# Two-layer cross-attention: the tail rebuilt, the seam between the layers reordered, the query bias moved to VectorE, the values product cut into quarters

### Which function is being tuned?

```python
def layer0(q, k, v, mask):                 # heads of 64
    qh, kh, vh = q @ Wq + bq, k @ Wk + bk, v @ Wv + bv      # split into heads
    attn = einsum('bqhd,bkhd->hbqk', qh, kh) * mask
    attn = exp(attn - max(attn)) * mask                     # max over everything
    attn = attn / (sum(attn, -1) + 1e-15)
    out = einsum('hbqk,bkhd->bqhd', attn, vh) @ Wo + bo
    return layernorm(out + q) * gamma + beta

def layer1(y, k, v):                       # heads of 32
    q, k, v = y @ Wq.T, k @ Wk.T, v @ Wv.T                  # split into heads
    attn = softmax(einsum('bhqd,bhkd->bhqk', q, k) / sqrt(32))
    ctx = einsum('bhqk,bhkd->bhqd', attn, v)
    return layernorm(y + ctx @ Wo.T + bo) * gamma1 + beta1
```

### What does the change do?

The value product of layer 0 writes a bank in four strips of 32 columns instead of two of 64. In the seam the loads of unnormalised results and of factors are issued in another order, the first output product takes its 16 matmuls with the high part before its 8 with the low part, the filler moves behind the first transposes, and the bias of layer 1's queries is computed by four multiply-and-sum instructions of VectorE during the first block of layer 0, from an extra load of 1 MB, rather than by 16 matmuls of TensorE. In the tail the sums of the last block come before its values; the reciprocals are spread by float32 matmuls without a split into high and low (both copies of the sum are added, hence the factor 0.5); factors, high and low parts are handled two chunks at a time; each of the four output tiles has a bank of its own and takes the high parts first; the work of block 6's output is placed earlier; and the final scaling and bias go to ScalarE and GpSimd, but for the last tile.

```diff
...
-        LAST_BANKS = [[*TQ_BANKS, *Z_BANKS], [*TQ_BANKS, *L_BANKS[0:2]]]
+        LAST_BANKS = [TQ_BANKS, L_BANKS[0:2]]
+        LAST_Z = [*Z_BANKS, *L_BANKS[2:4]]
+        def z_bank(i, n):
+            return LAST_Z[n] if i == NB - 1 else Z_BANKS[n % 2]
+        def pair_of(bank2):
+            return bank2[:].rearrange("p (c q) -> p c q", c=2)
...
+            sp.dma_start(wq1_nat, wq1_rows.rearrange("(c p) d -> p c d", p=P)).then_inc(rows_loaded, 16)
...
-            load_u(0, 0)
-            sp.wait_ge(rec_ready, 1)
-            store_r(0)
-            for n in range(1, QT):
-                load_u(0, n)
-            sp.wait_ge(r_stored, 16)
-            for n in range(QT):
+            def load_first(n):
                 for half in range(2):
                     sp.dma_start(r_first[half * DK0:(half + 1) * DK0, n, :],
                                  r_dram[0, n, half * C0:(half + 1) * C0, :].rearrange("r q -> (r q)")
                                  .partition_broadcast(DK0)).then_inc(first_loaded[n], 16)
+            load_u(0, 0)
+            sp.wait_ge(rec_ready, 1)
+            store_r(0)
+            load_u(0, 1)
+            sp.wait_ge(r_stored, 16)
+            load_first(0)
+            load_first(1)
+            for n in (2, 3):
+                load_u(0, n)
+                load_first(n)
...
-            store_last(0)
             store_half(NB - 2, 0)
-            store_last(1)
             store_half(NB - 2, 1)
-            store_last(2)
-            store_last(3)
+            for n in (0, 1, 3, 2):
+                store_last(n)
             sp.wait_ge(out_stored, 16 * (NB - 2 + 2 + QT))
...
-                    for a in range(HC0):
-                        h = HC0 * c + a
-                        last = nc.tensor.matmul(U_BANKS[c % 2][a * DK0:(a + 1) * DK0, :],
-                                                v0[:, b, h * DK0:(h + 1) * DK0], scores[:, h, :],
+                    for part in range(G):
+                        h, first = HC0 * c + part // 2, c * P + 32 * part
+                        last = nc.tensor.matmul(U_BANKS[c % 2][32 * part:32 * part + 32, :],
+                                                v0[:, b, first:first + 32], scores[:, h, :],
                                                 start=True, stop=True)
                     last.then_inc(u_psum_ready, 1)
                 if j == 0 and i > 0:
...
-            value_product(L_BANKS[0], wv1_sb, 0, 0).then_inc(kv1_psum_ready, 1)
+            def output_first():
+                pe.wait_ge(a0_hi_ready, 1)
+                pe.wait_ge(wo0_ready, 2)
+                pe.wait_ge(kv1_done, C1)
+                for c in range(C0):
+                    high = a_hi[:, 0, c * P:(c + 1) * P]
+                    nc.tensor.matmul(Z_BANKS[0][:], high, wo0_lo[:, c, :], start=(c == 0), stop=False)
+                    nc.tensor.matmul(Z_BANKS[0][:], high, wo0_hi[:, c, :], start=False, stop=False)
+                pe.wait_ge(a0_ready, 1)
+                for c in range(C0):
+                    last = nc.tensor.matmul(Z_BANKS[0][:], a_lo[:, 0, c * P:(c + 1) * P], wo0_hi[:, c, :],
+                                            start=False, stop=(c == C0 - 1))
+                last.then_inc(o0_ready, 1)
...
-            def query_bias(c):
-                for k in range(KC):
-                    last = nc.tensor.matmul(L_BANKS[2][:, c:c + 1], s_stage[:, k * E1 + c * P:k * E1 + (c + 1) * P],
-                                            b0_col[:, k:k + 1], start=(k == 0), stop=(k == KC - 1))
-                if c == C1 - 1:
-                    last.then_inc(bq1_psum_ready, 1)
...
             def spread_last(half, c):
-                pe.wait_ge(r1_ready, NB + half)
-                if half == 0 and c == 2:
+                if c == 0:
+                    pe.wait_ge(rec1_ready, NB + half)
+                    pe.wait_ge(*((den1_ready, NB) if half == 0 else (u1_saved, C1 * NB - 2)))
+                cols = slice(half * QB // 2, (half + 1) * QB // 2)
+                nc.tensor.matmul(pair_of(LAST_BANKS[half][c // 2])[:, c % 2, :], f(hs1[:, c, :]), den1[:, cols],
+                                 start=True, stop=True).then_inc(bc1_ready, 1)
+            def output_last(n):
+                i, half = NB - 1, n // 2
+                if n < 2:
                     pe.wait_ge(z1_ready, QT * (NB - 1))
-                if half == 1:
-                    pe.wait_ge(*((attn1_ready, C1 * (NB - 1) + c + 1) if c < 2 else (u1_saved, C1 * NB)))
-                cols = slice(half * QB // 2, (half + 1) * QB // 2)
-                nc.tensor.matmul(LAST_BANKS[half][c][:, cols], hs1[:, c, :], r1_split[:, cols],
-                                 start=True, stop=True).then_inc(bc1_ready, 1)
+                else:
+                    pe.wait_ge(u1_saved, C1 * NB)
+                for c in range(C1):
+                    if c % 2 == 0:
+                        pe.wait_ge(a1_hi_ready, C1 * (i + half) + c + 2)
+                    nc.tensor.matmul(LAST_Z[n][:], a1_hi[:, c, qcols(n)], wo1_lo[:, c, :], start=(c == 0), stop=False)
+                    nc.tensor.matmul(LAST_Z[n][:], a1_hi[:, c, qcols(n)], wo1_hi[:, c, :], start=False, stop=False)
+                for c in range(C1):
+                    if c % 2 == 0:
+                        pe.wait_ge(low_first_ready if c == 0 else low_second_ready, half + 1)
+                    last = nc.tensor.matmul(LAST_Z[n][:], a1_lo[:, c, qcols(n)], wo1_hi[:, c, :],
+                                            start=False, stop=(c == C1 - 1))
+                last.then_inc(o1_ready, 1)
...
-                output0(i, 0, C0 // 2 if before else 0)
+                if before:
+                    output0(i, 0, C0 // 2)
+                else:
+                    output_first()
...
                     pe.wait_ge(u_saved, (C0 + 1) * NB)
-                    value_product(L_BANKS[1], wv1_sb, 1, 0).then_inc(kv1_psum_ready, 1)
-                    pe.wait_ge(w1_loaded, 32)
-                    query_bias(0)
+                    value_product(L_BANKS[0], wv1_sb, 0, 0).then_inc(kv1_psum_ready, 1)
...
-                    for c in range(1, C1):
-                        query_bias(c)
+                    value_product(L_BANKS[1], wv1_sb, 1, 0).then_inc(kv1_psum_ready, 1)
...
-            sums1(i, 0)
             max_row1(i, 2)
-            sums1(i, 1)
             max_spread1(i, 2)
-            values1(i, 0)
-            values1(i, 1)
-            sums1(i, 2)
-            values1(i, 2)
-            sums1(i, 3)
-            values1(i, 3)
             for c in range(C1):
-                spread_last(0, c)
-            output1(i, 0)
+                sums1(i, c)
             for c in range(C1):
-                spread_last(1, c)
-            for n in range(1, QT):
-                output1(i, n)
+                values1(i, c)
+            for half in range(2):
+                for c in range(C1):
+                    spread_last(half, c)
+            for n in range(QT):
+                output_last(n)
...
             for h in range(H1 // 2, H1):
                 exponential1(i, h)
+            for n in (2, 3):
+                normal1(i - 1, n)
             for c in range(C1):
                 save_u1(i, c)
-            for n in range(QT):
-                normal1(i - 1, n)
             for half in range(2):
                 cols = slice(half * QB // 2, (half + 1) * QB // 2)
-                for c in range(C1):
-                    act.wait_ge(attn1_ready, C1 * (i + half) + c + 1)
-                    nc.scalar.activation(a1_hi[:, c, cols], a1_raw[:, c, cols], ACT.Copy).then_inc(a1_hi_ready, 1)
+                for c in range(0, C1, 2):
+                    act.wait_ge(attn1_ready, C1 * (i + half) + c + 2)
+                    nc.scalar.activation(a1_hi[:, c:c + 2, cols], a1_raw[:, c:c + 2, cols],
+                                         ACT.Copy).then_inc(a1_hi_ready, 2)
+            for n in range(QT - 1):
+                act.wait_ge(last_centered, n + 1)
+                act.wait_ge(rstd1_ready, NB + n + 1)
+                nc.scalar.activation(z1_last[:, n, :], z1_last[:, n, :], ACT.Copy,
+                                     scale=rs1[:, n:n + 1]).then_inc(last_scaled, 1)
...
+            def query_bias(c):
+                dve.wait_ge(rows_loaded, 16)
+                dve.wait_ge(consts_loaded, 16 * 7)
+                nc.vector.nop(nofuse=True)
+                nc.vector.tensor_tensor_reduce(out=wq1_nat[:, c, :], in0=wq1_nat[:, c, :], in1=beta0_b,
+                                               scale=1.0, scalar=0.0, op0=ALU.mult, op1=ALU.add,
+                                               accum_out=bq1_sb[:, c:c + 1]).then_inc(bq1_ready, 1)
             for c in range(C0):
                 q_low(0, c)
+                if c < C1:
+                    query_bias(c)
...
+            attention_first(0)
             k1_low(2)
             k1_low(3)
-            attention_first(0)
...
-                dve.wait_ge(rec1_ready, NB + half)
```

(173 more changed lines are left out.)

34 lines of the change are left out of this document (14 added, 20 removed).

### What does the profiler show before the change?

The page is one execution under the profiler, slowest core; times in us unless marked ns, Lnnn a source line. Parts: engine busy times, 40 slices in busy tenths (PEclk is TensorE's granted clock), DMA queues, the critical chain, the costliest instruction groups (busy, mean ns, idle before and its releaser), DMA issues.

```text
span 903.4 us, 11993 instructions
## 1 busy us (share of the span) xinstructions
PE 859.5 (95%) x4511; PEld 578.0 (64%) x4511; DVE 547.8 (61%) x1048; ACT 419.3 (46%) x566; POOL 452.9 (50%) x276
## 2 busy tenths in 40 slices
PE   7989999999999989999989999999999999999965
PEld 5567474756657464377567577677675776776733
DVE  1347565647566575786555565556565655565677
ACT  2325453735545354624534644534636445345350
POOL 0520404123040432257778689587786895873246
PEclk9999999999999999999989999999999999999988
DMA  9613234251614133984331431523514315220002
GB/s 346 253 58 140 96 151 176 73 219 41 236 60 188 66 136 143 298 293 135 109 114 47 152 94 47 173 67 93 176 48 146 94 48 172 66 90 1 1 1 93
DMA packets 47657, 111.55 MB, mean 123 GB/s; under 512 B 4720, under 2 KB 8560, under 8 KB 47600
## 3 DMA queue, kind: packets, MB, share of 16 engines
q1 hardware_dynamic: 47600, 110.78, 35.9%
HBM read 76.69 MB, written 34.08 MB: 123 GB/s over the span
## 4 chain that ended last, share of the span: by engine, by line
PE 74%; POOL 10%; DVE 5%; DMA 5%; issue 3%; ACT 2%; SPq 1%; POOLq 0%; DVEq 0%
PE bank L437 18%; PE bank L438 17%; PE bank L439 17%; PE bank L497 6%; PE bank L478 5%; PE bank L485 4%; PE bank L615 3%; POOL a_lo L1380 3%; POOL a_raw L1375 3%; POOL a_lo L1386 3%; PE bank L431 2%; DMA wv_sb<-wv 2%; DVE scores L1055 1%; PE bank L587 1%; DMA r_first<-r_dram 1%
## 5 line engine op out<-in xcount | busy, mean ns | idle before, releaser
L1347 POOL TENSOR_TENSOR x_lo<-x_raw,x_hi 128x2048 fp32r<-128x2048 f32 x8 | 38.8, 4853 | 236.3 <-ACT x_hi L806 236.3
L437 PE MATMUL bank<-wo_lo,a_hi 128*128 128x512 f32 x368 | 150.3, 409 | 6.5 <-DVE a_lo L1320 2.3
L438 PE MATMUL bank<-wo_hi,a_lo 128*128 128x512 f32 x368 | 145.4, 395 | 0.0
L439 PE MATMUL bank<-wo_hi,a_hi 128*128 128x512 f32 x368 | 145.4, 395 | 0.0
L1031 DVE CUSTOM_DVE_ANT_0 scores<-bank,mask_f 128x512 f32<-128x512 f32 x128 | 80.8, 687 | 58.1 <-PE bank L478 58.1
L437 PE MATMUL bank<-x_lo,wq_hi 128*128 128x512 f32 x256 | 102.9, 402 | 3.9 <-DVE q_lo L1022 3.0
L894 ACT ACTIVATE scores<-scores,sh 128x512 f32<-128x512 f32 x128 | 80.2, 709 | 55.5 <-DVE sh L1162 55.5
L1380 POOL TENSOR_TENSOR a_lo<-a_raw,a_hi 128x1024 fp32r<-128x1024 f32 x32 | 79.0, 2474 | 53.4 <-ACT a_hi L875 53.4
L438 PE MATMUL bank<-x_hi,wq_lo 128*128 128x512 f32 x256 | 100.4, 392 | 0.0
L439 PE MATMUL bank<-x_hi,wq_hi 128*128 128x512 f32 x256 | 100.3, 392 | 0.0
L816 ACT ACTIVATE q_hi<-bank,bq_sb 128x512 fp32r<-128x512 f32 x64 | 44.1, 689 | 117.8 <-PE bank L439 115.0
(11 more groups left out here) (141 smaller groups left out, 1579.7 us busy)
## 6 DMA issues: line engine op xcount, KB each, us to landing
u_dram<-u_out SPq DMA_DIRECT2D x8, 2048.0 KB, 7.4
a_raw<-u_dram SPq DMA_DIRECT2D x32, 512.0 KB, 3.6
r_bc<-r_dram SPq DMA_DIRECT2D x56, 256.0 KB, 4.9
x_raw<-x_t SPq DMA_DIRECT2D x8, 1024.0 KB, 5.7
xn<-x_n SPq DMA_DIRECT2D x8, 1024.0 KB, 5.6
xb_dram<-xn SPq DMA_DIRECT2D x8, 1024.0 KB, 5.2
z<-xb_dram SPq DMA_DIRECT2D x32, 256.0 KB, 2.8
out<-z SPq DMA_DIRECT2D x6, 1024.0 KB, 6.7
```

What stands on the lines that cost most here:

```text
L437: nc.tensor.matmul(dst, lh, rl, start=first, stop=False)
L438: nc.tensor.matmul(dst, ll, rh, start=False, stop=False)
L439: return nc.tensor.matmul(dst, lh, rh, start=False, stop=last)
```

### How fast was the old version?

| what | value |
|---|---|
| median of three runs | 904.1 us |
| profiled execution, its own time | 905.17 us |
| span in the trace | 903.4 us |
| TensorE busy | 859.5 us, 95% |
| VectorE, GpSimd, ScalarE busy | 547.8, 452.9, 419.3 us |
| granted TensorE clock, mean | 0.983 |
| share of the chain that ended last | PE 74%, POOL 10%, DVE 5%, DMA 5% |
| layer 0's values, L497 | 256 records in 62.0 us |
| row sums, L485 | 512 records in 66.5 us |
| query bias at the seam, L572, in the chain | 0.79 us (x8) and 2.57 us (x24) |
| value product of layer 1, second batch, L431, in the chain | 3.44 us (x8) |
| split matmuls just behind the bias, each in the chain | 0.43 us, later 0.23 us |

### Did it help?

Change in run time: -1.7%.

| | before | after |
|---|---|---|
| median of four runs | 904.03 us (903.29 to 904.75) | 888.62 us (887.09, 888.14, 889.11 and 1701.76) |
| ratio | | 0.9826, 95% interval 0.9803 to 0.9848 |
| profiled execution | 905.17 us | 889.11 us |
| span | 903.4 us | 887.3 us |
| mean granted TensorE clock | 0.983 | 0.992 |

The gain is 15.4 us by the medians and 15.7 by the ratio. The run of 1701.76 us counts in the median and not in the ratio; no trace of it was kept, so why it took twice as long stays open.

A forecast was written before the change was run, and what follows sets the result against it. TensorE was taken to bound the kernel nearly everywhere, waiting at the seam between layers and in the tail. 904.1 less 3.9 (values), 5.5 (seam) and 10.2 (tail) gave 884.5 us, range 878 to 893.

The forecast's parts named there:

- Values in quarters: Layer 0's values: quarters cost the same per column, sums lose 0.14 us of shape change; 3.9 us over 28 groups.
- The way to a slower kernel: Layer 0's values: quarter matmul takes as long as a half, weight load not hidden; about 948 us, slower 0.04.
- The tail: After the last block: sums before values, reciprocal wait filled, four outputs without bank waits; 11 us less some for clock, 10.2.
- its 11 us: Tail: outputs from about 876 to 886, then 6 us normalisation and store; end moves from 903.4 to about 892.
- The seam: Between the layers: high parts first and factors loaded earlier start the output product 4.9 us sooner; sum about 5.5 us.
- the filler come back later: Seam: the filler reappears later, +3.4 us, where the query bias goes, -3.4 us.
- about 1 us of clock behind the bias: Matmuls behind the query bias keep the full clock rather than 0.43 us apart; about 1 us.
- GpSimd and the loads of block 1 as a risk: Seam: reordering may leave part of the gain to GpSimd or the loads of block 1; no size given.

### Why was the prediction right on the time and wrong in one of its three terms?

The time was forecast at 884.5 us, with a range of 878 to 893, and came out at 888.6; the 4.1 us between them are about what the seam fell short by. The gain was to be 3.9 us from the values in quarters, 5.5 from the seam and 10.2 from the tail.

**The main cause of the gain is the rebuilt tail, with the quarters second.** The tail's changes alone took the kernel from 904.46 to 894.1 us (0.9899, interval 0.9872 to 0.9926; 9.1 us by the ratio), the quarters alone to 899.13 us (0.995, 0.9921 to 0.9979; 4.5 us). The two together, with everything else as before, took 889.25 us (0.9845), and the whole change 0.9826. That leaves 0.2% for the seam and the query bias, with intervals that overlap.

**Values in quarters (forecast 3.9 us, measured 4.5): right.** The step was that four strips of 32 columns cost what two of 64 do, and that the row sums behind them no longer pay for a change of shape. In the chain the strips took 1.85 us instead of 1.87 per group and the sums 0.86 instead of 1.00, 0.16 us per group, and the lead grew by 0.6 us per block, from 0.7 us at block 0 to 4.3 at block 6. With the quarters alone the wait for the first low part at the seam also fell, from 1.24 to 0.34 us, which the forecast had put under the seam. The Trainium skill, page "TensorEngine Tiling (Array Packing)", section "Key Properties", says that a change of tiling mode drains TensorE. The trace agrees as far as a time can show it: the sums took 0.14 us less once the values had their shape. The way to a slower kernel, a quarter that takes as long as a half, did not come: 512 records of 32 columns kept TensorE busy for 61.8 us, 256 of 64 columns for 62.0.

**The tail (forecast 10.2 us): right in size and in its main steps, with terms that cancelled.** In the traces it gained 11.2 us up to the last VectorE instruction, in four places: 2.1 us up to the divisors, with the last maxima and then all the sums ahead of the values; 2.4 us from the divisors to the first output matmul (6.7 instead of 9.1 us), where the split of the factors is gone and float32 spreads follow the values; 3.4 us in the four output tiles (11.6 instead of 15.0 us); and 3.2 us in what VectorE does behind the last matmul (4.9 instead of 8.2 us). The last stores give back 0.6, which leaves about 10.6 us. The forecast had come to its 11 us, put at 10.2, in another way. It had the outputs begin at 876 us on the clock of the kernel before, 1.8 us earlier; without the lead that comes from ahead of the tail they began 4.6 us earlier. It gave the outputs 10 us and they took 11.6; it gave normalisation and store 6 us and they took 8.0. That these errors cancel is luck.

The clock was part of it: before, TensorE was busy for 2.09 of the 9.20 us ahead of the outputs, and the stretch of the outputs was granted 0.82 of full speed; now it is busy throughout and granted 1.00. Its split products lie 0.23 us apart at the higher of the two levels (2.4 GHz) and 0.43 at the lower (1.2 GHz).

**The seam (forecast 5.5 us): the term that was mis-sized; it measured 1.7 us by the ratios and 0.6 by the medians, not separated from zero.** The forecast let the first output product start 4.9 us sooner, let the filler come back later and the query bias go (3.4 us each, against one another), and added about 1 us of clock behind the bias.

These steps were seen. The output product starts straight behind the last sums, without waiting for a low part. Compared with the kernel that keeps quarters and tail and has the old seam, and counted from the last sums of layer 0, it starts 3.7 us earlier. Behind the query bias the granted clock was 0.73 (from 415.6 to 422.0 us of the kernel before), in the same place of the changed kernel 1.00, and this brought 1.6 us.

Two steps failed. First, the 3.7 us are no more than the filler, which comes back behind the transposes. The forecast counted a wait of 1.24 us for the low part on top, and in the three kernels with quarters and the old seam that wait was 0.34 us or none: the quarters had already taken it. Second, a lead of TensorE in block 0 was taken for time at the end. It shrank from 3.7 us at the first output product to 2.4 at the transposes of block 0, rose to 3.4 with the clock, fell back to 1.8 at the next batch of logits, and was 0.3 at the transposes of block 1. In another pair of executions, with one load of block 2 moved in both, it went from 3.1 to 0.1 us on the same way.

Waits for less busy engines and for transfers stand where the lead went. TensorE waits 1.09 us for VectorE's addition in block 0. The second batch of logits waits for VectorE's maxima and takes 2.05 us instead of 0.51. GpSimd waits 0.55 us in one execution, 2.23 us in another, for the factors of block 1 from DRAM, which without the seam's changes it did not; the DMA queue asked for them 0.9 and 4.4 us later than without these changes. The forecast named GpSimd and the loads of block 1 as a risk and left at most 0.4 us for it (its terms add up to 5.9 us, put at about 5.5). These places are read from traces; no run moved the load of block 1's factors or VectorE's maxima, so which of them would give the lead back is open.

**A tempting explanation fell.** In block 1 of the changed kernel TensorE stands for 6.4 us before the factors of block 0 are spread, because ScalarE waits in its queue for block 2's first tile. Taking ScalarE out of that order left the time at 888.75 us, and the wait came back as 6.23 us before the next output product, since GpSimd too had to see block 2's factors land first. Asking for those factors before two residual loads that stand in the same DMA queue and wait for GpSimd took both waits away and the time to 882.05 us (0.9755). But the same move without the seam's changes gave 882.93 us (0.9775). So that landing costs over 6 us in either kernel, and is a limit that the forecast and the change both passed over; to lift it does not bring the seam's lead back.

### What carries over to other kernels?

A wait that is taken off the fullest engine at the start of a pipeline is worth what is left of it where the next transfer gates the next stage: follow the lead from step to step in two traces, and count it only where it still stands. Count such a lead from a step ahead of the change: 1.0 of 4.8 us stood there already, as a difference between two executions. A tail with nothing behind it passes its gain on to the end, and a denser tail also kept TensorE's clock (1.00 against 0.82). When one engine's wait moves to the next instruction without a change in time, look for what all the waiting engines wait for; here it was one load behind two others in an in-order queue.

### What did the runs show of the hardware that was not expected?

Four float32 matmuls of 32 columns into one bank ran in the time of two of 64 (1.85 and 1.87 us per group of eight and four matmuls). TensorE's clock was low behind a stretch in which it was busy nearly all the time (8.83 of 8.90 us) with transposes, a value product and matmuls of a single column: granted 0.73 in the 6.4 us that follow. In the kernel with quarters, the new tail and the old seam it was 0.76 in 6.8 us at the same place; with a second value product in place of the single columns it stayed at 1.00. And the seam, bound by stores and loads through DRAM, differs between executions of the same code: TensorE waited 1.24 us for the first low part in the kernel before, and 2.32 us in the one with the rebuilt tail alone, which is identical up to there.
